# Graph network on one core: 8 of 49 mask blocks of a range are copied plainly, and VectorE adds the picks' part

**Profiler page.** One profiled execution on the slowest core, in us unless ns is written; L12 is line 12 of the kernel. 1 busy time (PEld: TensorE's weight loads), 2 busy tenths in 40 slices (PEclk: granted clock), 3 DMA queues, 4 the chain that ended last, 5 costly groups with the idle time before them and its releaser, 6 DMA issues.

```text
span 7080.0 us, 51192 instructions
## 1 busy us (share of the span) xinstructions
PE 3934.2 (56%) x16577; PEld 1818.6 (26%) x16577; DVE 4140.1 (58%) x6311; ACT 858.9 (12%) x2421; POOL 3222.7 (46%) x3300
## 2 busy tenths in 40 slices
PE   7540154533564499886465565555655564555565
PEld 5320121211121144443122222222222222222222
DVE  7599275633564488886455555554655564555564
ACT  0000010000000376774100001000010000000000
POOL 0300445656566443433545444545445545545543
PEclk9999587766787799998687777777877787777787
DMA  6556433322343599997322223222232222322221
GB/s 254 229 216 271 123 122 104 114 79 70 104 125 90 105 198 184 199 195 149 92 82 86 79 84 86 79 77 79 83 86 79 77 84 72 98 76 79 87 83 57
DMA packets 367935, 820.09 MB, mean 116 GB/s; under 512 B 101885, under 2 KB 222547, under 8 KB 367491
## 3 DMA queue, kind: packets, MB, share of 16 engines
q0 software_dynamic: 145712, 329.41, 21.3%
q1 hardware_dynamic: 172564, 408.70, 16.7%
q10 hardware_dynamic: 49392, 78.70, 3.8%
HBM read 579.98 MB, written 236.57 MB: 115 GB/s over the span
## 4 chain that ended last, share of the span: by engine, by line
another core or an unknown queue 19%; PE 17%; issue 9%; DVE 6%; DMA 0%; POOL 0%; ACT 0%; SPq 0%; DVEq 0%; POOLq 0%; ACTq 0%
PE c_wide L2141 16%; DVE c_even L2229 2%; DVE c_odd L2229 1%; DVE c_staged L2244 1%; PE c_product L2173 1%; PE c_product L2174 1%; DVE c_best_t L2236 0%; PE c_turned L2162 0%; DVE c_even L2226 0%; DMA c_source<-table 0%; PE c_turned L2185 0%; POOL table L2026 0%; DVE c_source L2216 0%; DVE c_staged L2252 0%
## 5 line engine op out<-in xcount | busy, mean ns | idle before, releaser
L2141 PE MATMUL c_wide<-c_choice,c_parts 128*128 128x512 fp8e4 (+1 forms) x8232 | 1897.4, 389 | 1667.3 <-remote 639.4
L2015 POOL DMA_INDIRECT c_ring<-table,near x1720 | 1644.9, 956 | 1029.6 <-issue 520.5
L2141 PEld LDWEIGHTS c_wide<-c_choice,c_parts 128*128 128x128 bf16 x8232 | 829.4, 105 | 2710.1 <-issue 1588.3
L2229 DVE TENSOR_TENSOR c_even<-c_even,c_wide 128x896 f32<-128x896 f32 x672 | 726.9, 1082 | 841.2 <-remote 601.2
L2229 DVE TENSOR_TENSOR c_odd<-c_odd,c_wide 128x896 f32<-128x896 f32 x644 | 696.7, 1082 | 764.9 <-remote 600.4
L1326 PE MATMUL a_wide<-a_choice,a_parts 128*128 128x512 fp8e4 (+1 forms) x2058 | 523.7, 405 | 524.3 <-DVE a_hidden L1412 278.1
L1412 DVE TENSOR_TENSOR a_hidden<-a_wide,a_minus_bt 128x896 f32<-128x896 f32 x343 | 372.2, 1085 | 693.7 <-remote 539.7
L1205 POOL DMA_INDIRECT a_ring<-table_a,near x430 | 460.7, 1071 | 542.3 <-DVE a_value L1473 372.5
L1734 PE MATMUL b_agg<-b_mass,b_h_row 128*128 128x512 f32 (+1 forms) x1372 | 592.8, 570 | 139.2 <-DMA b_mass<-masks 138.4
L1695 ACT ACTIVATE b_mass<-b_onehot,mask_r 128x128 f32<-128x128 bf16 x2058 | 625.7, 388 | 260.6 <-DVE b_onehot L1757 260.4
L1673 POOL DMA_DIRECT2D b_mass<-masks x343 | 296.5, 864 | 543.6 <-ACT b_mass L1695 507.6
(11 more groups left out here) (283 smaller groups left out, 3227.3 us busy)
## 6 DMA issues: line engine op xcount, KB each, us to landing
masks<-n_zeros SPq DMA_DIRECT2D x196, 784.0 KB, 12.5
b_mass<-masks POOLq DMA_DIRECT2D x343, 448.0 KB
c_choice<-chosen SPq DMA_DIRECT2D x196, 784.0 KB
a_pick_row<-picks ACTq DMA_DIRECT2D x343, 224.0 KB
chosen<-a_choice SPq DMA_DIRECT2D x49, 784.0 KB
c_ring<-table,near POOLq DMA_INDIRECT x1720
c_source<-table SPq DMA_DIRECT2D x28, 448.0 KB
a_ring<-table_a,near POOLq DMA_INDIRECT x430
```

The lines of the kernel that those rows point to most:

```text
L2015: pool.indirect_dma_start(ring[:, at + j, :], None, table1[layer % 2], bass.IndirectOffsetOnAxis(near[:, u, j:j + 1], 0)).then_inc(landed[ ...
L2141: last = pe.matmul(wide[q][:, lo_c:hi_c], parts[:, s, part, :], choice[e][:, s % CHUNK, lo_c:hi_c], start=(part == 0), stop=(part == 2))
L2229: dve.tensor_tensor(side[:, :], side[:, :], found, ALU.max).then_inc(taken, 1)
```

**Timings so far.**

| what | before |
|---|---|
| time, median of 3 (lowest to highest) | 7042.2 us (7023.4 to 7072.53) |
| the profiled execution: its own time, and its span | 7081.74 us, 7080.0 us |
| busy share of the span: PE, DVE, ACT, POOL | 56%, 58%, 12%, 46% |
| first and last start of the weighing on ScalarE (L1695) | 2401.1 us, 3292.3 us |
| all DMA queues, mean over the span | 116 GB/s |
| hardware queue q1, whole kernel | 408.70 MB in 16.7% of 16 engines' span |
| mask transfer: count, size | 343, 448.0 KB |

**Task.**

```python
h = relu(xc @ W1[:d] + xn @ W1[d:] + b1)           # per edge
mask = sigmoid(h @ W2 + b2)[:, 0]
seg_sum = segment_sum(mask, row, num_segments=n)
w = mask / (seg_sum[row] + 1e-09)
agg = segment_sum(w[:, None] * xn, row, num_segments=n)
out_emb = where((deg > 0)[:, None], 0.5 * x + 0.5 * agg, x)
return relu(out_emb @ Wl + bl)
```

**Modification.** Sixteen of a range's 49 blocks are not piled (u = 2, 5, 8, ... 47). Every second one of these (u = 2, 8, ... 44) becomes plain. For a plain block the picks' part is scaled into a buffer of its own (one of two new ones), the masks are copied into the block's buffer with no addition and without waiting for the weighing, and VectorE adds the two, four blocks later, before TensorE uses the block. The other 41 blocks of a range stay as they were.

```diff
+        PLAIN = STRAIGHT[0::2]
+        PLAIN_RING = 4
...
+            picked = [sb(f"b_picked{e}", [P, RANGE, P]) for e in range(2)]
...
+            def weighed_of(eng, k):
+                if not is_plain(k):
+                    wait_free(eng, k)
+                    return mass[k % M_RING]
+                if plain_by(k) > 2:
+                    eng.wait_ge(pick_added, plain_by(k) - 2)
+                return picked[plain_by(k) % 2]
+
+            def wait_mass(eng, k):
+                if is_plain(k):
+                    eng.wait_ge(pick_added, plain_by(k))
+                else:
+                    eng.wait_ge(mass_loaded[k % M_RING], loads_by(k) * 16)
...
-                    pool.wait_ge(weighed_made, k + 1)
-                    pool.wait_ge(rest_weighed, k + 1)
-                    pool.dma_start(flat[e], masks[u * P:(u + 1) * P, cb * RCOLS:(cb + 1) * RCOLS],
-                                   accum_op=ALU.add).then_inc(mass_loaded[e], 16)
+                    if is_plain(k):
+                        wait_free(pool, k)
+                        pool.dma_start(flat[e], masks[u * P:(u + 1) * P, cb * RCOLS:(cb + 1) * RCOLS]
+                                       ).then_inc(plain_loaded[plain_by(k) % PLAIN_RING], 16)
+                    else:
+                        pool.wait_ge(weighed_made, k + 1)
+                        pool.wait_ge(rest_weighed, k + 1)
+                        pool.dma_start(flat[e], masks[u * P:(u + 1) * P, cb * RCOLS:(cb + 1) * RCOLS],
+                                       accum_op=ALU.add).then_inc(mass_loaded[e], 16)
...
+                def add_picked(k):
+                    e, n = k % M_RING, plain_by(k)
+                    dve.wait_ge(plain_loaded[n % PLAIN_RING], len(range(n, 0, -PLAIN_RING)) * 16)
+                    dve.wait_ge(weighed_made, k + 1)
+                    dve.wait_ge(rest_weighed, k + 1)
+                    dve.tensor_tensor(mass[e][:, :, :], mass[e][:, :, :], picked[n % 2][:, :, :], ALU.add
+                                      ).then_inc(pick_added, 1)
...
                     cb, u = done // TILES, done % TILES
+                    if is_plain(done):
+                        add_picked(done)
                     if u in PILED:
                         heap(done)
```

More of the change, by code:

```diff
@@ L1557, in gnn, with is_plain, plain_by, loads_by @@
         STRAIGHT = tuple(u for u in range(TILES) if u not in PILED)
+        PLAIN = STRAIGHT[0::2]
+        PLAIN_RING = 4
+        def is_plain(k):
+            return k % TILES in PLAIN
+        def plain_by(k):
+            return k // TILES * len(PLAIN) + sum(u <= k % TILES for u in PLAIN)
+        def loads_by(k):
+            return sum(not is_plain(j) for j in range(k % M_RING, k + 1, M_RING))
         def piled_by(k):
@@ L1592, in gnn @@
             rest_weighed = sem("b_rest_weighed")
+            plain_loaded = [sem(f"b_plain_loaded{e}") for e in range(PLAIN_RING)]
+            pick_added = sem("b_pick_added")
             piled = sem("b_piled")
@@ L1692, in _ @@
                     act.wait_ge(hot, k + 1)
-                    wait_free(act, k)
+                    weighed = weighed_of(act, k)
                     for c in range(SCALED):
-                        last = act.mul(mass[k % M_RING][:, c, :], onehot[e][:, c, :],
+                        last = act.mul(weighed[:, c, :], onehot[e][:, c, :],
                                        mask_r[:, u, cb * RANGE + c:cb * RANGE + c + 1])
@@ L1731, in _ @@
                         pe.wait_ge(joined, cb - 1)
-                    pe.wait_ge(mass_loaded[e], (k // M_RING + 1) * 16)
+                    wait_mass(pe, k)
                     for lo_c, hi_c in ((0, BANK), (BANK, RCOLS)):
@@ L1762, in weigh_rest @@
                     cb, u = k // TILES, k % TILES
-                    wait_free(dve, k)
+                    weighed = weighed_of(dve, k)
                     for c in range(SCALED, RANGE):
                         s = cb * RANGE + c
-                        last = dve.tensor_scalar(mass[k % M_RING][:, c, :], up_row[:, :], pick_f[:, u, s:s + 1],
+                        last = dve.tensor_scalar(weighed[:, c, :], up_row[:, :], pick_f[:, u, s:s + 1],
                                                  mask_r[:, u, s:s + 1], ALU.is_equal, ALU.mult)
                     last.then_inc(rest_weighed, 1)
+                def add_picked(k):
[5 more added lines that the diff above has]
+                                      ).then_inc(pick_added, 1)
                 def heap(k):
                     cb, u, e = k // TILES, k % TILES, k % M_RING
-                    dve.wait_ge(mass_loaded[e], (k // M_RING + 1) * 16)
+                    wait_mass(dve, k)
                     if u == PILED[0]:
```

**Effect.** New time over old: 1.005, so close to no change.

The changed kernel is slower: 7086.85 us, median of 42 runs, against 7051.99 us for the kernel before in 42 runs; the ratio is 1.005, with a 95% interval of 1.0033 to 1.0066. The kernel became 35 us slower where 7003 us, some 39 us faster, had been forecast; 7086.85 us also lies above the forecast's range of 6958 to 7060 us.

What follows compares the result with a forecast made beforehand. The prediction took the software queue's adding transfers to bound the aggregation stage. Plain copies would free 34 to 62 us; couplings would eat a quarter or so, leaving about 38 us, or 0.5%: 7003 us, range 6958 to 7060.

Steps and rivals of the forecast that it cites:

- the queue's saving: Aggregation stage, software queue: each of 56 plain blocks frees 0.6 to 1.1 us, 34 to 62 us in all.
- the bound: Aggregation stage: the adding transfers take 94.3% of the 16 DMA engines' time and set its length; VectorE comes next, 84% busy.
- VectorE's 61 us of additions: Aggregation stage: 56 additions of 128x896 f32 on VectorE, about 1.09 us each, falling partly into its idle time.
- VectorE's sum, 809 us: Aggregation stage: 0.84 times 891 us plus 61 us of VectorE work, against 829 to 857 us by the transfers.
- a quarter or so of the gain: Aggregation stage: loss expected from VectorE 94 to 98% busy, in order, and TensorE waiting for its addition; about 38 us left.
- The strongest way to the other side: Software queue: plain copies cost nearly what adding ones do, VectorE's 61 us fall largely outside its waits; 7080 us, no own chance.

**Why the prediction was wrong.**

The main cause of the slower time is a hold of TensorE at each range's end. TensorE takes its blocks in order; the plain block of source tile 8 needs VectorE's addition; and that addition stands, in VectorE's order, behind the division of the range before, which takes some 12 us. Put alone into the kernel before, with no plain copies and an operation of 0.17 us in the addition's place, this hold made the kernel 39 us slower (7012.88 against 6973.44 us, ratio 1.0056) and the aggregation stage in the trace 25 us longer. Taken out of the changed kernel, by making tile 11 plain in place of tile 8, it brought the time back level with before (ratio 0.9995, where the change had 1.005) and the stage from 939 to 899 us. The hold is not the only cost. With the hold left in and the additions cut to one column in 128, the time was level with before as well (ratio 0.9996, stage 900 us). So the hold and the additions' work together cost more than the copies save, and each by itself about as much as they save.

The account, against a median of 6967.51 us for the kernel before on one chip: with plain copies, but with neither the hold nor the additions' work, 6927 us, -40; with the whole additions as well 6964 us, +37; with the hold as well, which is the change itself, +38, if its ratio of 1.005, measured where the kernel before took 7052 us, is carried over to this chip (7002 us). Together +35 us. By the intervals each step is uncertain by 20 to 30 us. The stages of the traces, 901, 881, 899 and 939 us, give -20, +18 and +40, together +38. Both measures agree on the hold; the first two steps are twice as large by the medians, and both rest on the one kernel of 6927 us. Which is nearer stays open.

Point by point:

- The forecast said that each plain block frees 0.6 to 1.1 us of the queue, 34 to 62 us in all. The trace after shows 34 us less of the queue's time in the stage; with the copies alone, no hold and almost no additions, it was 45 us less, and the kernel 40 us faster by the medians (20 us by the stage). So the queue's saving was forecast rightly, between the lower end and the middle; how much of it reaches the time is the open part.
- The forecast took the transfers for the bound, and VectorE's 61 us of additions for work that falls partly into its idle time; it checked only that VectorE's sum, 809 us, stayed under the stage. VectorE was indeed not full: busy 787 of 939 us, 84%, where 94 to 98% had been forecast. Where the queue only adds and nobody waits for the result, 60.7 us of extra work on VectorE made no difference that could be measured (ratio 0.9989). But with the copies, and with TensorE waiting for each addition, the same work cost 37 us by the medians and 18 us by the stages. Two explanations remain, and no run separates them: the freer queue leaves VectorE's own pace as the limit after each division, or TensorE, which now needs the additions, waits for their length (45.3 us of waits with whole additions, 17.5 us with cut ones).
- The step that failed is the sentence that TensorE's waiting for the addition, with VectorE's load, would eat "a quarter or so of the gain". It was a guess, of 10 us or so, with no row behind it. Measured, the two took 75 us by the medians (58 by the stages), which is more than the whole gain; the hold alone is 38 of them. The hold could have been worked out: the division's 1.1 + 1.1 + 5.8 + 4 x 1.1 us are in VectorE's rows, VectorE handles tile 5, the division, and then tiles 6, 7 and 8 one by one, four blocks late, and in the kernel before TensorE used just that time to work through tiles 6, 7 and 8. A sum over the whole stage can't show such a wait.
- TensorE was nearer to the bound than VectorE (before, busy 803 and 735 of the stage's 901 us), and the forecast did not weigh it. In a steady stretch of the kernel before it was busy 61.67 of 65 us; with the copies and next to no additions it was 60.52 us, and the rate 213 GB/s where it had been 215:

```profile
2590.00:2655.00 65.00, 61.67 (x156) 28.65 (x154) 52.12 (x75) 51.86 (x171) 33.91 (x36) 0.99 1.07 215
```

```profile
2487.00:2552.00 65.00, 60.52 (x156) 28.63 (x154) 51.43 (x79) 50.74 (x169) 32.99 (x36) 0.99 1.02 213
```

  (The columns are busy PE, PEld, DVE, ACT and POOL, the granted clock, the DMA share and GB/s; the first line is the kernel before, the second the one with copies and no hold.) An engine at 95% has little room to make up 11 us of standing still, six times; of the 65 us of waits that the hold alone brought, 39 us reached the time by the medians, 25 by the stage. A busy TensorE is not TensorE at its peak, so this is a reading and not a measured bound.
- The hold also lets the clock fall. In the 12 us in which TensorE stood still for most of the time, the granted clock was 0.51, the lower of its two levels (1.2 and 2.4 GHz), and the four matmuls of tile 8 took 3.35 us, where four of the same shapes took 1.67 us while the clock was at the upper level. The Trainium skill, in "TensorE: Matmul & The Clock Gate", section "What's actually happening", states that the clock is halved when the engine has been idle; the row of 0.51 agrees. The kernel before had such a stretch too, at 0.61, and over the whole stage the clock was 0.93 after and 0.94 before, so only a part of this is new.
- The strongest way to the other side named the wrong mechanism (copies as dear as adding transfers); the kernel with copies and almost no additions, at 0.9938, excludes it. That its 7080 us came near the measured 7087 is in the main luck.

**What to carry to other kernels.**

Where a block's last step moves to an engine that works in order, look at what that engine has queued before it at the worst place, not at the mean: here one long stretch of other work per range, in front of one addition, cost about as much as all the transfers saved. Choose which blocks get the new step so that none of them is due just behind such a stretch; moving one of eight blocks was worth 38 us. And do not take added work for free because it was free before: 61 us on VectorE cost nothing measurable where no engine waited for them and the transfers were as before, and 18 to 37 us beside the faster transfers with TensorE waiting for each piece.

**What the runs showed of the hardware.**

An adding transfer of 448 KB on the software queue costs the 16 DMA engines about 2.4 us (193 GB/s between 2420 and 3280 us of the kernel before); the same transfer without the addition costs 0.6 to 0.9 us less, a quarter to a third or a little more (842 us of queue time for the stage before, 846 and 849 us in the two other kernels that only add, and 808, 802, 797 and 796 us in the four with 56 plain ones). Each plain block also took 64 packets fewer (51408 against 47824 packets for 56 blocks, at the same 162.88 MB).
